# One bias instruction per head, and the keys' mean square on GpSimd, in a four-layer block on eight cores

## The chip, the cores and the metric

The kernel runs on the 8 cores of one Trainium2 chip, each with its own half of one of 4 sequences (256 of 512 rows); nothing is exchanged between them. The metric is the device time of the slowest core in microseconds (us). PE is TensorE, DVE VectorE, ACT ScalarE, POOL GpSimd, SP the queue that issues the loads.

## The reference, cut to what matters

Four layers, one after the other, each added to x: a selective state-space scan over the context, a gated feed-forward (1408 wide), cross-attention with 16 heads of 128, and a mixture of 8 experts. The change lies in the cross-attention, of which this is computed:

```python
def rmsnorm(x, g, eps=1e-5):
    var = jnp.mean(jnp.square(x), axis=-1, keepdims=True)
    return x * jax.lax.rsqrt(var + eps) * g
q = rmsnorm((hidden_states @ Wq).reshape(B, Sq, H, D), gq)
k = rmsnorm((encoder_hidden_states @ Wk).reshape(B, Skv, H, D), gk)
v = (encoder_hidden_states @ Wv).reshape(B, Skv, H, D)
scores = jnp.einsum('bqhd,bkhd->bhqk', q, k) * scale
attn = jax.nn.softmax(scores, axis=-1)
out = jnp.einsum('bhqk,bkhd->bqhd', attn, v)
return out.reshape(B, Sq, H * D) @ Wo
```

## The kernel before, in words

Every engine has its program written out by hand, with semaphores between them. Matrix products run in three passes of a high and a low part: ACT makes the high part as a rounded copy (`..._hi`), DVE or POOL the low part as the difference (`..._lo`). Engines work through their own list in order.

Attention works on pairs of heads, p = 0 to 7, heads a = 2p and b = 2p + 1. A core has 256 query rows (TT = 2 tiles of 128) and 512 keys (ST = 4 tiles). For a pair, PE makes the keys (`keys`, in two halves m = 0 and 1 of two key tiles each, both heads side by side), later turns them (`keys_turned`), makes `queries`, `scores(h)` into one PSUM bank for each tile, turns the probabilities (`turn`), multiplies with the values (`head`), and adds to the output in four banks (`output`). PSUM results of most of these pass through a ring of four banks; DVE's last reading of a bank frees it (`c_free`).

The norm of the keys takes five steps in a half m. ACT squares the keys (`keys_squares`, L772). DVE sums them over 128 columns to four sums per partition (`keys_sums`, L1087), and makes the mean plus epsilon, `c_kms`, of them (L1091). POOL raises it to the power -1/2 (`key_norm`, L554, `c_rk`). DVE multiplies the keys with it (`keys_normed`, L1098, `c_kn`), and PE turns `c_kn`.

The softmax of a head: DVE takes the maximum over the 512 scores for each of the two tiles (L1163), then with two instructions of one column each makes the exponential's bias, minus maximum times the queries' inverse norm (`c_nmax`, L1168). ACT's two exponentials (`softmax`, L830) each wait for their own column. DVE makes the reciprocals of the sums (`sums`, L1175), POOL scales the probabilities (`probs`, L577, `c_p`).

POOL has other work between: the low parts of the attention's weights (`pair_lo`, L384, `c_w`; "K", "Q" and "O" are the keys', queries' and output's weights; "Q" and "O" 1024 columns, "K" 512), the queries' norm (L571), and in pairs 3 to 5 parts of expert 0. In the loop over p its order is: (`split_down` of expert 0 in p = 5), `pair_lo(p+1, "O")`, `probs(2p+1)`, `pair_lo(p+2, "K")`, (part of expert 0), `query_norm(p+1)`, `pair_lo(p+2, "Q")`, `key_norm(p+2, 0)`, `probs(2p+2)`, `key_norm(p+2, 1)`.

DVE's order in the same loop is: `maxima(b)`, `turned_lo(a)` (`c_pT`), `keys_normed(p+1, 1)`, `sums(b)`, `query_lo(p+1)`, `key_lo(p+1, 0)`, `head_lo(a)`, `turned_lo(b)`, `key_lo(p+1, 1)`, `query_squares(p+1)`, `keys_sums(p+2, 0)`, `maxima(b+1)`, `head_lo(b)`, `sums(b+1)`, `keys_normed(p+2, 0)`, `keys_sums(p+2, 1)`, `values_lo(p+1)` (`c_vlo`, L1116). ACT's: `turned_hi(a)`, `softmax(b)`, `query_hi(p+1)`, `key_hi(p+1, 0)`, `head_hi(a)`, `turned_hi(b)`, `key_hi(p+1, 1)`, `pair_hi(p+2, "Q")`, `keys_squares(p+2, 0)`, `head_hi(b)`, `softmax(b+1)`, `keys_squares(p+2, 1)`, `values_hi(p+1)`. PE's: `scores(b)`, `turn(a)`, `queries(p+1)`, `keys_turned(p+1, 0)`, `head(a)`, `turn(b)`, `keys_turned(p+1, 1)`, `query_squares(p+1)`, `keys(p+2, 0)`, `scores(b+1)`, `head(b)`, `keys(p+2, 1)`, `output(p)`.

The keys of pair 0 are made inside the feed-forward (step 7 of 11 on PE, sums and norm after step 7 on DVE and POOL), those of pair 1 between feed-forward and loop.

Of the kernel before, what the change touches and what calls it, by code (L numbers as in the profile page):

```python
# [12 lines left out]
ALU = mybir.AluOpType  # L13
# [6 lines left out]
T = S // HALVES  # L20
TT = T // P
C = 256
ST, DK, CK = S // P, D // P, C // P
EPS = 1e-5
# [16 lines left out]
HD, NH = 128, 16  # L41
# [35 lines left out]
def need(eng, sem, count):  # L77

    if count > 0:
        eng.wait_ge(sem, count)  # L80
# [71 lines left out]
def build(nc, small_in, x_own, x_gate, ctxT_in, in_wT, dtT, ffn_w, down_s, value_w, attn_w, expert_w, out):  # L152
# [18 lines left out]
    minus_half = keep("minus_half", [P, 16])  # L171
# [61 lines left out]
    c_kss = sb("c_kss", [P, ST * 2])  # L233
    c_kms = sb("c_kms", [P, ST * 2])
    c_rk = sb("c_rk", [P, ST * 2])
    c_qms = sb("c_qms", [P, 2 * TT])
    c_rq = sb("c_rq", [P, 2, 2 * TT])
    c_max = sb("c_max", [P, 2, TT])
    c_nmax = sb("c_nmax", [P, 2, TT])
# [123 lines left out]
    def c_done(what):  # L363

        return COUNTED[what] + 1

    def score_bank(h, j):
        return bank[2 + j] if h < NH - 1 else ring_bank(("S", j))
# [28 lines left out]
    with nc.Block() as block:  # L397
# [70 lines left out]
        def _(pool):  # L468
# [81 lines left out]
            ffn_scaled(F_SPLIT)  # L550

            def key_norm(p, m):
                pool.wait_ge(c_kms_s, 2 * p + m + 1)
                nc.gpsimd.tensor_tensor(c_rk[:, m * ST:(m + 1) * ST], c_kms[:, m * ST:(m + 1) * ST], minus_half[:, 0:ST],  # L554
                                        ALU.pow).then_inc(c_rk_s, 1)

            for t in range(FT):
                if F_SPLIT <= t + 2 < FT:
                    ffn_lo(t + 2)
                    if t + 3 < FT:  # L560
                        ffn_scaled(t + 3)
                if t in START_SPLITS and t < FT - 1:
                    pair_lo(pool, *START_SPLITS[t])
                if t == KEYS_AT + 1:
                    for m in range(2):
                        key_norm(0, m)
# [20 lines left out]
            for m in range(2):  # L587
                key_norm(1, m)
# [32 lines left out]
        def _(act):  # L621
# [200 lines left out]

            def softmax(h):
                p, m = divmod(h, 2)
                for j in range(TT):
                    act.wait_ge(c_nmax_s, h * TT + j + 1)
                    if h >= 2:
                        act.wait_ge(c_ring, c_done(("T", h - 2, 1)))
                        act.wait_ge(c_rsum_s, h - 1)
                    nc.scalar.activation(c_p[:, h % 2, j, :], score_bank(h, j)[:, :], ACT.Exp,  # L830
                                         bias=c_nmax[:, h % 2, j:j + 1],
                                         scale=c_rq[:, p % 2, m * TT + j:m * TT + j + 1],
                                         accum_out=c_sum[:, h % 2, j:j + 1]).then_inc(c_exp, 1)
# [24 lines left out]
            for j in range(TT):  # L858
                act.wait_ge(cn.xn, TT + j + 1)
                nc.scalar.activation(x[:, j, :], bank[j][:, :], ACT.Copy).then_inc(f_x, 1)  # L860
            query_hi(0)
            softmax(0)
            pair_hi(1, "O")
            pair_hi(2, "K")
# [72 lines left out]
        def _(dve):  # L937
# [146 lines left out]
            def keys_sums(p, m):  # L1084
                mine = slice(m * ST, (m + 1) * ST)
                dve.wait_ge(c_ksq_s, 2 * p + m + 1)
                nc.vector.reduce_sum(c_kss[:, mine], c_ksq[m].rearrange("p (j d) -> p j d", d=HD), AX_X  # L1087
                                     ).then_inc(c_kss_s, 1)
                dve.wait_ge(c_kss_s, 2 * p + m + 1)
                need(dve, c_rk_s, 2 * (p - 1) + m + 1)  # L1090
                nc.vector.tensor_scalar(c_kms[:, mine], c_kss[:, mine], 1.0 / HD, EPS, ALU.mult, ALU.add  # L1091
                                        ).then_inc(c_kms_s, 1)

            def keys_normed(p, m):
                dve.wait_ge(c_rk_s, 2 * p + m + 1)
# [63 lines left out]
            def maxima(h):  # L1159
                p, m = divmod(h, 2)  # L1160
                for j in range(TT):
                    dve.wait_ge(c_score, h * TT + j + 1)
                    nc.vector.reduce_max(c_max[:, h % 2, j:j + 1], score_bank(h, j)[:, :], AX_X).then_inc(c_max_s, 1)  # L1163
                dve.wait_ge(c_rq_s, p + 1)
                need(dve, c_exp, (h - 1) * TT)
                for j in range(TT):
                    dve.wait_ge(c_max_s, h * TT + j + 1)
                    nc.vector.scalar_tensor_tensor(c_nmax[:, h % 2, j:j + 1], c_max[:, h % 2, j:j + 1], -1.0,  # L1168
                                                   c_rq[:, p % 2, m * TT + j:m * TT + j + 1], ALU.mult, ALU.mult
                                                   ).then_inc(c_nmax_s, 1)  # L1170

            def sums(h):
                dve.wait_ge(c_exp, (h + 1) * TT)
# [24 lines left out]
            for j in range(TT):  # L1198
                row_eps(dve, cn, j, j)
            rows_norm(dve, cn, range(TT), lambda j: bank[j])  # L1200
            keys_sums(1, 0)
            for i in range(2):
                hi, lo = halves_of(c_xT, i)
                ring_lo(("X", i), lo, hi)
            keys_sums(1, 1)
            for m in range(2):
                keys_normed(1, m)
# [526 lines left out]
```

## Time and profile before

| | |
|---|---|
| runs | 459.09 us median of 3 (455.97 to 459.95) |
| profiled execution | 461.14 us, its span 459.3 us on the slowest core (450.1 to 459.3) |
| busy of the span | PE 84%, PE weight loads 69%, DVE 74%, POOL 61%, ACT 56% |
| granted PE clock | 0.916 to 0.947 of full speed over the cores |
| chain that ended last | DVE 35%, PE 35%, issue 12%, ACT 8%, POOL 5%, DMA 4% |

The state-space layer fills the first 138 us, the feed-forward the time to about 205 us, attention that to about 366 us, the experts the rest. Busy shares are means over these. A timeline row gives the start and the duration of an instruction (or of a run of equal ones) and, in brackets, how long its engine had stood idle in front of it and what ended that. An instruction's duration begins when it is issued to its engine, so that it can contain a wait for a path to memory.

### The profile page before, as it was taken

The page shows a single profiled execution, that of the slowest core. Times are in us where ns is not written, and L with a number is a line of the kernel's source. Part 1 is how long each engine was busy: PE and PEld are TensorE (multiplying, and loading weights), DVE is VectorE, ACT ScalarE, POOL GpSimd, SP SyncE. Part 2 cuts the span into 40 slices and gives each one's busy share as a digit, 9 for nine tenths or more (in the row PEclk, how much of TensorE's full clock was granted, in tenths as well). Part 3 has the DMA queues.
Part 4 walks back from the last instruction along what each step waited for, and adds up shares of the span by engine and source line. Part 5 has one row for each costly group of instructions (what it writes and reads, how often), then busy time and mean ns, then how long its engine had stood idle before and what let it go on. Part 6 is the DMA issues. An engine that isn't in the chain of part 4 may idle for free.

```text
span 459.3 us, 6264 instructions; the slowest of 8 cores (450.1 to 459.3 us)
## 1 busy us (share of the span) xinstructions
PE 384.9 (84%) x2236; PEld 317.0 (69%) x2236; DVE 339.2 (74%) x498; ACT 256.0 (56%) x398; POOL 281.5 (61%) x175
## 2 busy tenths in 40 slices
PE   5775687777777978989898988989898889499997
PEld 1323555545525967968798887989787679499995
DVE  1889999999986535777677878777787566955353
ACT  3446477777761535463767568666757547143510
POOL 1565899998913468955565766786772346445440
PEclk9897799999976998999899999989999989888888
DMA  8929300000005264421345123221310012333301
GB/s 207 324 103 300 95 0 1 1 0 1 0 1 194 79 176 147 137 70 30 120 151 202 51 69 94 69 68 49 120 65 0 2 30 109 138 137 137 139 1 46
DMA packets 9103, 42.08 MB, mean 92 GB/s; under 512 B 976, under 2 KB 1104, under 8 KB 7408
## 3 DMA queue, kind: packets, MB, share of 16 engines
q1 hardware_dynamic: 9072, 41.68, 28.1%
q8 instruction: 18, 0.29, 0.3%
q14 instruction: 13, 0.11, 0.1%
HBM read 41.12 MB, written 0.56 MB: 91 GB/s over the span
## 4 chain that ended last, share of the span: by engine, by line
DVE 35%; PE 35%; issue 12%; ACT 8%; POOL 5%; DMA 4%; SPq 1%; DVEq 0%; ACTq 0%; POOLq 0%
PE bank L356 13%; PE bank L1643 8%; DVE state L1038 8%; DMA f_raw<-ffn_w 4%; PE bank L1453 4%; DVE c_kms L1091 2%; DVE y L1026 2%; DVE c_max L1163 2%; DVE c_pT L1105 2%; DVE c_kss L1087 2%; POOL f_w L498 2%; PE bank L1502 2%; PE bank L1559 2%; DVE c_nmax L1168 2%; ACT f_w L634 2%
## 5 line engine op out<-in xcount | busy, mean ns | idle before, releaser
L536 POOL TENSOR_TENSOR drive<-du,Brow 128x1024 f32<-128x1024 f32 (+1 forms) x34 | 75.8, 2266 | 3.4 <-DVE state L1038 1.7
L1038 DVE TENSOR_TENSOR_SCAN state<-bank,drive 128x512 f32<-128x512 f32 x64 | 72.8, 1191 | 0.0
L582 POOL TENSOR_TENSOR e_w<-e_raw,e_w 128x2048 fp32r<-128x2048 f32 (+1 forms) x9 | 40.9, 4540 | 34.7 <-ACT e_w L849 34.7
L713 ACT ACTIVATE bank<-delta,aneg 128x512 f32<-128x512 f32 x64 | 44.1, 692 | 20.9 <-DVE state L1038 19.3
L1643 PE MATMUL bank<-e_xT,e_w 128*128 128x256 f32 x384 | 51.8, 299 | 0.0
L1643 PEld LDWEIGHTS bank<-e_xT,e_w 128*128 128x128 f32 x384 | 51.2, 211 | 0.7
L384 POOL TENSOR_TENSOR c_w<-c_raw,c_w 128x1024 fp32r<-128x1024 f32 (+1 forms) x24 | 48.6, 2027 | 0.0
L577 POOL TENSOR_SCALAR c_p<-c_p,c_rsum 128x512 f32<-128x512 f32 x32 | 22.7, 723 | 31.7 <-DVE c_rsum L1175 31.7
L1453 PE MATMUL bank<-f_xT,f_w 128*128 128x256 f32 x264 | 35.3, 293 | 6.2 <-POOL f_w L498 6.2
L1453 PEld LDWEIGHTS bank<-f_xT,f_w 128*128 128x128 f32 x264 | 33.7, 197 | 9.1 <-POOL f_w L498 8.2
L1423 PE MATMUL bank<-ident,state 128*128 128x128 f32 x128 | 24.3, 295 | 17.3 <-DVE state L1038 17.3
L1423 PEld LDWEIGHTS bank<-ident,state 128*128 128x128 f32 x128 | 14.7, 144 | 33.9 <-DVE state L1038 27.9
L498 POOL TENSOR_TENSOR f_w<-f_raw,f_w 128x512 fp32r<-128x512 f32 x11 | 21.9, 1995 | 25.6 <-ACT f_w L634 25.6
L830 ACT ACTIVATE c_p<-bank,c_nmax,c_rq 128x512 f32<-128x512 f32 x32 | 24.7, 777 | 19.9 <-DVE c_nmax L1168 19.9
L356 PE MATMUL bank<-e_w,e_hs 128*128 128x512 f32 x96 | 27.5, 446 | 6.3 <-DVE e_hs L1276 6.3
L849 ACT ACTIVATE e_w<-e_raw 128x3072 fp32r<-128x3072 f32 (+1 forms) x10 | 22.6, 2256 | 10.3 <-PE bank L356 9.2
L356 PEld LDWEIGHTS bank<-e_w,e_hs 128*128 128x128 f32 x96 | 20.9, 225 | 10.6 <-DVE e_hs L1276 6.5
L1394 PE MATMUL bank<-v_w_first,ctxT 128*128 128x256 f32 x96 | 24.8, 405 | 3.8 <-ACT c_vraw L704 3.8
L356 PE MATMUL bank<-c_pT,c_vhi 128*128 128x256 f32 x120 | 23.8, 297 | 2.0 <-DVE c_pT L1105 2.0
L356 PE MATMUL bank<-c_w,c_ctx 128*128 128x256 f32 x192 | 25.4, 282 | 0.0
L1528 PE MATMUL bank<-c_xT,c_w 128*128 128x256 f32 x192 | 25.2, 286 | 0.0
L356 PE MATMUL bank<-c_k,c_q 128*128 128x512 f32 x96 | 24.9, 394 | 0.2 <-DVE c_q L1105 0.2
(187 smaller groups left out, 914.4 us busy)
## 6 DMA issues: line engine op xcount, KB each, us to landing
e_raw<-expert_w SPq DMA_DIRECT2D x8, 1536.0 KB, 8.2
f_raw<-ffn_w SPq DMA_DIRECT2D x11, 768.0 KB, 5.1
c_raw<-attn_w SPq DMA_DIRECT2D x16, 512.0 KB, 3.9
Brow<-B_rows SPq DMA_DIRECT2D x4, 1024.0 KB, 10.3
c_raw<-attn_w SPq DMA_DIRECT2D x8, 256.0 KB, 3.2
v_w_first<-value_w SPq DMA_DIRECT2D x1, 1536.0 KB, 16.2
state<-x_gate SPq DMA_DIRECT2D x1, 1024.0 KB, 11.0
ctxT<-ctxT SPq DMA_DIRECT2D x2, 256.0 KB, 3.8
```

What stands on the lines that cost most here:

```text
L356: i = nc.tensor.matmul(o, a, m, start=(n == 0), stop=(n == len(steps) - 1))
L384: eng.tensor_tensor(c_w[:, p % 2, 1, at:to], c_raw[:, at:to], c_w[:, p % 2, 0, at:to].bitcast(F32), ALU.subtract).then_inc(c_wlo[w], 1)
L498: nc.gpsimd.tensor_tensor(f_w[:, t % F_SPLIT, 1, 0], f_raw[:, t % F_RAW, 0], f_w[:, t % F_SPLIT, 0, 0].bitcast(F32), ALU.subtract).then_in ...
L536: nc.gpsimd.tensor_tensor(drive[:, n % 2, tiles], du[:, tiles, :], bc(Brow[:, n, :].unsqueeze(1), [P, tiles.stop - tiles.start, S]), ALU.m ...
L582: nc.gpsimd.tensor_tensor(e_w[e % E_SPLIT][:, 1, first:last], e_raw[:, e % E_RAW, first:last], e_w[e % E_SPLIT][:, 0, first:last].bitcast( ...
L713: nc.scalar.activation(bank[t][:, :], delta[:, t, :], ACT.Exp, scale=aneg[:, t * NS + n:t * NS + n + 1]).then_inc(a_decay, 1)
L1038: nc.vector.tensor_tensor_scan(state[:, n % 2, t, :], bank[t][:, :], drive[:, n % 2, t, :], 0.0, ALU.mult, ALU.add).then_inc(a_scan, 1)
L1394: last = nc.tensor.matmul(o[:, j * HW:(j + 1) * HW], ctxT[:, k, tile:tile + P], v_weight(p, k), start=(k == 0), stop=(k == CK - 1))
L1423: i = nc.tensor.transpose(bank[STATE_BANK + j][:, t * P:(t + 1) * P], state[:, n % 2, t, T + j * P:T + (j + 1) * P], ident[:, :])
L1453: i = nc.tensor.matmul(bank[4 + 2 * (t % 2) + which][:, 0:T], f_w[:, t % F_SPLIT, w, which, k * P:(k + 1) * P], f_xT[:, v, k, :], start=(n ...
L1528: i = nc.tensor.matmul(o[:, m * T:(m + 1) * T], weight(p, WQ, k * HW + m * HD, HD)[w], c_xT[:, v, k, :], start=(n == 0), stop=(n == len(ST ...
L1643: last = nc.tensor.matmul(bank[4 + 2 * (e % 2) + which][:, i * T:(i + 1) * T], e_w[e % E_SPLIT][:, w, which, k * EI + i * P:k * EI + (i + ...
```

## The change

DVE no longer makes `c_kms`; POOL makes it itself in `key_norm`, from `c_kss`, directly in front of the power, with a wait for its own result between the two. DVE's two `c_nmax` instructions of a head become one over both columns, which waits for both maxima; `c_nmax_s` counts heads in place of tiles, and ACT waits once for a head, ahead of both exponentials. No data and no other order changes.

```diff
             def key_norm(p, m):
+                mine = slice(m * ST, (m + 1) * ST)
+                pool.wait_ge(c_kss_s, 2 * p + m + 1)
+                nc.gpsimd.tensor_scalar(c_kms[:, mine], c_kss[:, mine], 1.0 / HD, EPS, ALU.mult, ALU.add).then_inc(c_kms_s, 1)
                 pool.wait_ge(c_kms_s, 2 * p + m + 1)
-                nc.gpsimd.tensor_tensor(c_rk[:, m * ST:(m + 1) * ST], c_kms[:, m * ST:(m + 1) * ST], minus_half[:, 0:ST],
-                                        ALU.pow).then_inc(c_rk_s, 1)
+                nc.gpsimd.tensor_tensor(c_rk[:, mine], c_kms[:, mine], minus_half[:, 0:ST], ALU.pow).then_inc(c_rk_s, 1)
...
             def softmax(h):
                 p, m = divmod(h, 2)
+                act.wait_ge(c_nmax_s, h + 1)
+                if h >= 2:
+                    act.wait_ge(c_ring, c_done(("T", h - 2, 1)))
+                    act.wait_ge(c_rsum_s, h - 1)
                 for j in range(TT):
-                    act.wait_ge(c_nmax_s, h * TT + j + 1)
-                    if h >= 2:
-                        act.wait_ge(c_ring, c_done(("T", h - 2, 1)))
-                        act.wait_ge(c_rsum_s, h - 1)
...
             def keys_sums(p, m):
                 mine = slice(m * ST, (m + 1) * ST)
                 dve.wait_ge(c_ksq_s, 2 * p + m + 1)
+                need(dve, c_kms_s, 2 * (p - 1) + m + 1)
                 nc.vector.reduce_sum(c_kss[:, mine], c_ksq[m].rearrange("p (j d) -> p j d", d=HD), AX_X
                                      ).then_inc(c_kss_s, 1)
-                dve.wait_ge(c_kss_s, 2 * p + m + 1)
-                need(dve, c_rk_s, 2 * (p - 1) + m + 1)
-                nc.vector.tensor_scalar(c_kms[:, mine], c_kss[:, mine], 1.0 / HD, EPS, ALU.mult, ALU.add
-                                        ).then_inc(c_kms_s, 1)
...
                 need(dve, c_exp, (h - 1) * TT)
-                for j in range(TT):
-                    dve.wait_ge(c_max_s, h * TT + j + 1)
-                    nc.vector.scalar_tensor_tensor(c_nmax[:, h % 2, j:j + 1], c_max[:, h % 2, j:j + 1], -1.0,
-                                                   c_rq[:, p % 2, m * TT + j:m * TT + j + 1], ALU.mult, ALU.mult
-                                                   ).then_inc(c_nmax_s, 1)
+                dve.wait_ge(c_max_s, (h + 1) * TT)
+                nc.vector.scalar_tensor_tensor(c_nmax[:, h % 2, :], c_max[:, h % 2, :], -1.0,
+                                               c_rq[:, p % 2, m * TT:(m + 1) * TT], ALU.mult, ALU.mult).then_inc(c_nmax_s, 1)
```

## Rows read from the trace of the kernel before

**Rows 1.** The page, section 4: the chain that ended last, by engine, by line.

```profile
DVE 35%; PE 35%; issue 12%; ACT 8%; POOL 5%; DMA 4%; SPq 1%; DVEq 0%; ACTq 0%; POOLq 0%
PE bank L356 13%; PE bank L1643 8%; DVE state L1038 8%; DMA f_raw<-ffn_w 4%; PE bank L1453 4%; DVE c_kms L1091 2%; DVE y L1026 2%; DVE c_max L1163 2%; DVE c_pT L1105 2%; DVE c_kss L1087 2%; POOL f_w L498 2%; PE bank L1502 2%; PE bank L1559 2%; DVE c_nmax L1168 2%; ACT f_w L634 2%
```

**Rows 2.** PE's waits, 213 to 372 us: us in total, times, longest.

```profile
PE bank L1502 <- DVE c_kn L1098: 10.5, 6, 1.9
```

**Rows 3.** Windows: busy us (count) of PE, PEld, DVE, ACT, POOL; clock, DMA, GB/s.

```profile
252.50:272.20 19.70, 17.91 (x130) 16.53 (x129) 15.84 (x27) 13.04 (x25) 12.62 (x11) 1.00 0.23 72
```

**Rows 4.** Timeline, PE, one pair: start us, us, what, count, idle before it.

```profile
251.71 1.56 PE L356 MATMUL bank<-c_k,c_q 128*128 128x512 f32 x6
...
258.72 1.52 PE L356 MATMUL bank<-c_k,c_q 128*128 128x512 f32 x6
...
260.87 3.11 PE L1528 MATMUL bank<-c_xT,c_w 128*128 128x256 f32 x24
265.77 0.63 PE L1502 MATMUL bank<-ident,c_kn 128*128 128x128 f32 x4 [1.79 <-DVE c_kn L1098]
```

**Rows 5.** Timeline, DVE, the same pair.

```profile
253.27 1.49 DVE L1091 TENSOR_SCALAR c_kms<-c_kss 128x4 f32<-128x4 f32 x1
254.67 1.28 DVE L1163 TENSOR_REDUCE c_max<-bank 128x1 f32<-128x512 f32 x2
255.87 0.27 DVE L1168 SCALAR_TENSOR_TENSOR c_nmax<-c_max,c_rq 128x1 f32<-128x1 f32 x2
...
259.12 0.25 DVE L1091 TENSOR_SCALAR c_kms<-c_kss 128x4 f32<-128x4 f32 x1
259.27 1.22 DVE L1116 TENSOR_TENSOR c_vlo<-c_vraw,c_vhi 128x1024 fp32r<-128x1024 f32 x1
260.41 1.27 DVE L1163 TENSOR_REDUCE c_max<-bank 128x1 f32<-128x512 f32 x2
261.61 2.22 DVE L1168 SCALAR_TENSOR_TENSOR c_nmax<-c_max,c_rq 128x1 f32<-128x1 f32 x2
```

**Rows 6.** Timeline, ACT, the same pair.

```profile
254.80 0.48 ACT L766 ACTIVATE c_o<-bank,gains 128x256 fp32r<-128x256 f32 x1 [2.28 <-PE bank L356]
256.05 0.78 ACT L830 ACTIVATE c_p<-bank,c_nmax,c_rq 128x512 f32<-128x512 f32 x1 [0.78 <-DVE c_nmax L1168]
```

**Rows 7.** Timeline, POOL, the same pair.

```profile
252.34 2.40 POOL L384 TENSOR_TENSOR c_w<-c_raw,c_w 128x1024 fp32r<-128x1024 f32 x1
254.84 1.01 POOL L554 TENSOR_TENSOR c_rk<-c_kms,minus_half 128x4 f32<-128x4 f32 x1
257.98 1.36 POOL L577 TENSOR_SCALAR c_p<-c_p,c_rsum 128x512 f32<-128x512 f32 x2 [2.14 <-DVE c_rsum L1175]
259.45 1.91 POOL L554 TENSOR_TENSOR c_rk<-c_kms,minus_half 128x4 f32<-128x4 f32 x1
261.34 2.40 POOL L384 TENSOR_TENSOR c_w<-c_raw,c_w 128x1024 fp32r<-128x1024 f32 x1
```

**Rows 8.** Timeline, POOL, the start: a small instruction that waits for another.

```profile
9.00 0.28 POOL L478 TENSOR_TENSOR gqk<-small 128x1 f32<-128x1 f32 x1 [7.41 <-DMA small<-small]
9.38 0.30 POOL L480 TENSOR_SCALAR gqk<-gqk 128x1 f32<-128x1 f32 x1
```

**Rows 9.** Timeline, feed-forward: a DVE instruction between two of POOL.

```profile
187.54 2.41 POOL L384 TENSOR_TENSOR c_w<-c_raw,c_w 128x1024 fp32r<-128x1024 f32 x1
187.60 2.63 DVE L1127 TENSOR_TENSOR f_hs<-f_h,f_hs 128x256 fp32r<-128x256 f32 x1 [0.49 <-ACT f_hs L794]
...
189.90 1.48 POOL L498 TENSOR_TENSOR f_w<-f_raw,f_w 128x512 fp32r<-128x512 f32 x1
```

**Rows 10.** Timeline, feed-forward: a DVE instruction beside POOL's powers.

```profile
193.72 1.99 POOL L554 TENSOR_TENSOR c_rk<-c_kms,minus_half 128x4 f32<-128x4 f32 x2
194.27 0.17 DVE L1091 TENSOR_SCALAR c_kms<-c_kss 128x4 f32<-128x4 f32 x1
```

**Rows 11.** The instructions of L1091: duration ns min/median/max, first and last start.

```profile
L1091 DVE TENSOR_SCALAR c_kms<-c_kss x16: 170/256/1601, 193.1 to 339.6; 128x4 f32<-128x4 f32 x16
```

## The prediction

> **What bounds the kernel now.** I first read the page's chain of work that ended last: DVE and PE hold 35% of it each, and `c_kms` of L1091, a scaling of four numbers per partition, holds 2%, as does `c_nmax` of L1168 [rows 1]. Both lines belong to attention, so the next view was what PE waited for there: 10.5 us in 6 waits before `keys_turned` (L1502), each ended by `c_kn` on DVE, the longest 1.9 us [rows 2]. The windows give one steady pair of heads: 19.70 us long, PE busy 17.91 us, its clock granted in full [rows 3]. So PE stands still once in a pair, for 1.79 us [rows 4], and a pair can't become shorter than about 17.9 us by an edit that leaves PE's work alone. Whatever the change gives, it gives through that one wait, six times.
>
> The timelines of this pair say where the wait comes from. On DVE `c_kn` stands behind `c_pT`, and that behind `c_nmax` of head b, which starts at 261.61 and is over only at 263.83, two instructions of 0.14 us each when nothing is in their way (0.27 for two at 255.87) [rows 5]. On GpSimd `c_w` of "O" runs from 261.34 to 263.74 [rows 7]. `c_nmax` ends with it. The first `c_kms` of the pair is the same: 1.49 us, ended at 254.76, where `c_w` of "Q" ends at 254.74; unhindered it takes 0.17 [rows 5, 7, 11]. A DVE instruction whose tensors all lie in SBUF waits while GpSimd's `c_w` runs.
>
> **The change, part by part** (times are of the pair of [rows 4 to 7]).
>
> *First half, `c_kms` leaves DVE.* The scores of head b+1 start at 251.71 and take 1.56, so they are there at 253.27, when `c_kms` starts [rows 4, 5]. The two maxima (1.28, PSUM in, not held) can start there and end at 254.5 in place of 255.95. `c_nmax` then meets the end of `c_w` at 254.74 and is done by 254.9. ScalarE is in order: `head_hi` runs 254.80 to 255.28 [rows 6] and waits for PE, which doesn't move. So the exponentials start at 255.21, not at 256.05: 0.84 us earlier. This is worth nothing on PE by itself; it moves what follows: reciprocals, `c_p` on GpSimd (257.98), `c_vlo` (259.27).
>
> *GpSimd's new instruction.* For a `tensor_scalar` on four numbers GpSimd has no row. The nearest is one number: 0.30 us, and 0.10 from the end of one to the start of the next that waits for it [rows 8]. I take 0.40 for both; the upper end is 0.7, as for being caught once behind a DVE instruction of some 0.3 us. In the first half it lies in GpSimd's idle time before 257.1: `c_w` ends at 254.74, plus 0.40 and a power of 1.01 [rows 7] makes 256.15, and the first `c_kn` comes at 257.0. Cost nothing.
>
> *Second half, the race.* DVE holds the path for `c_vlo` once `c_p` ends, at 258.50 now (259.34 less 0.84), so `c_vlo` ends at 259.63 (in place of 260.49) [rows 5, 7]. Why it goes ahead of the new instruction: a DVE instruction that already waits goes in between two of GpSimd's; `f_hs`, waiting since 187.60, ended at 190.23, inside the next GpSimd instruction that starts at 189.90 [rows 9]. Removing the second `c_kms` (0.25) gives DVE nothing here, as `c_vlo` waits for `c_p` anyway. Now GpSimd. Before: the power, already issued, ended 0.87 after `c_vlo` and `c_w` started at +0.85 (261.34). After: the mean ends about +0.14 (0.30 less what of it lies ahead of its read, as the power's 1.01 became 0.87), +0.10, +1.01: `c_w` starts at +1.23, that is 260.86. DVE: its second maximum waits for the scores of head b, which PE ends at 258.72 + 1.52 = 260.24 [rows 4]; 0.7 for the maximum, 0.03 for waiting for its own result (which the single instruction must, where the first of two did not): `c_nmax` at 260.97. GpSimd is ahead by 0.11. At 187.54 it was ahead of `f_hs` by 0.06 and held it for its whole 2.41 us [rows 9]. So `c_nmax` **still loses**, and is freed when `c_w` ends, at 260.86 + 2.40 = 263.26 instead of 263.74. Gain 0.48 us per pair, straight into PE's wait (1.79 to 1.31). The power itself holds nobody: `c_kms` at 194.27 took its 0.17 in the middle of two powers that run from 193.72 to 195.71 [rows 10].
>
> The Trainium skill's page "SBUF — State Buffer", section "SBUF: two separate sides", says that the pair of ports shared by VectorE and GpSimd is locked for a full instruction. For `c_w` the trace agrees (2.22 us for 0.27 of work); for the power it doesn't, by the row at 194.27. By the rule `f_hs` of the feed-forward's last steps, which falls among the first powers, would wait up to 1.01 once, and the sum would be up to 457.2 instead of 456.2.
>
> *One `c_nmax` for two.* It takes 0.14 us off DVE per head and puts 0.03 to 0.10 onto the way to the first exponential. In the second half DVE is held anyway. Zero; ends: 16 heads by 0.1, 1.6 us either way. ScalarE's fewer waits: zero.
>
> *Pair 0 in the feed-forward and pair 1 ahead of the loop.* DVE loses a 0.17 (least of 16 [rows 11]), GpSimd's queue gets 0.40 twice each, with `f_w` behind it. Zero; 0.8 earlier to 0.8 later.
>
> **Sum:** 6 pairs by 0.48 = 2.9 us. The profiled execution took 461.14 (span 459.3), and would take 458.2; that execution is 2.05 above the median of 459.09, so I forecast **456.2** for the median.
>
> **Rivals.**
> *W, DVE wins the race.* The 0.11 us is less than I know of the mean's price. If mean and wait cost 0.55 in place of 0.40, or the scores are there 0.15 earlier, `c_nmax` is done at 261.1, `c_pT` and `c_kn` by about 263.3, and PE's queries end at 260.87 + 3.11 = 263.98: PE doesn't wait any more. Five pairs gain their wait whole (10.5 less the longest, 1.9 = 8.6); the pair in which GpSimd has an expert's instruction of 2.4 us in front of `c_w` gains 0.5, since its `c_p` is then late. 9.1 us: 450.0. For it: if the exponentials came no earlier, DVE would ask at +1.22 against +1.23. Against it: the row at 187.54. A mixture of pairs lies between, around 453.
> *S, the queue of GpSimd.* If the exponentials gain less than 0.38 us (`c_nmax` of the first half held by the mean and the power rather than going in between, or `head_hi` later) and the race is lost, `c_w` of "O" starts at +1.23 instead of +0.85 and every pair is 0.38 longer: 2.3 us, 461.4. It decides from an equal shift of 0.38 on. Against it: 0.84 is read from rows whose ends meet within 0.02.
> *N, nothing arrives.* The change removes work, but the same `c_w` holds `c_nmax` to the same moment, because `c_w` is tied to something that I took as moved. 459.1.
>
> **How the numbers follow.** Chances: the forecast 0.45, W 0.33, a mixture 0.09, N 0.06, S 0.07. The forecast's own range is 454.5 to 457.7 (unknown terms, not all on one side). The range for 8 in 10 must take in W: 449.2 to 458.8; what is left out is S, half of N and the low tail of W. One per cent, 4.6 us, is about what can be told from no change. Faster by more than that (below 454.5): W, most of the mixture, a little of the forecast, 0.44. Within: 0.52. Slower (above 463.7): only S with a mean twice as dear, 0.04.
>
> **What would show it.** Exponentials of the even heads directly behind `head_hi` (gap 0.78 gone): the first half. `c_vlo` directly behind `c_p`, the mean only after `c_vlo`. Then `c_nmax` of the odd heads: still about 2.2 us long, six times, and 7.5 us of PE's wait left at L1502: forecast; 0.14 long and that wait under 1 us: W. A mean of more than 0.4 us on GpSimd when free would upset the race; a `c_nmax` held by the power would upset my reading of the row at 194.27; a lower granted clock in the pairs would take part of either gain back (PE is never far from bound).

## The result and the profile after

The changed kernel takes 451.13 us (median of 4 runs, 450.55 to 451.67) against 457.85 us for the kernel before in the same sessions: a ratio of 0.9863, 95% interval 0.9825 to 0.9900. It is 1.4% faster. 456.2 us was forecast; the time lies in the range of 449.2 to 458.8, 5 us under the point, and outside the forecast's own range of 454.5 to 457.7. The profiled execution took 451.02 us, its span 449.2 us on the slowest core.

The chain that ended last, by engine and by line (the page, section 4), answers to [rows 1]:

```profile
PE 40%; DVE 26%; POOL 10%; issue 8%; ACT 8%; DMA 4%; POOLq 1%; SPq 1%; DVEq 0%; ACTq 0%
PE bank L356 18%; DVE state L1040 7%; PE bank L1640 6%; DMA f_raw<-ffn_w 4%; PE bank L1577 4%; POOL f_w L498 3%; POOL f_raw L492 2%; DVE c_max L1162 2%; DVE c_pT L1104 2%; DVE y L1028 2%; ACT f_w L636 2%; PE bank L1450 2%; ACT e_w L851 2%; 
```

DVE has gone from 35% to 26%, `c_kms` and `c_nmax` have left the list, and POOL, which makes the mean now, has 10% in place of 5%. PE's waits in attention answer to [rows 2]:

```profile
PE bank L1499 <- DVE c_kn L1097: 5.4, 6, 1.0
```

Still six waits, and the longest is 1.0 us in place of 1.9. The timelines of the pair that answers to [rows 4 to 7], engine by engine: start us, us, what, and in brackets the idle time before:

```profile
256.29 1.53 PE L356 MATMUL bank<-c_k,c_q 128*128 128x512 f32 x6
...
262.59 0.63 PE L1499 MATMUL bank<-ident,c_kn 128*128 128x128 f32 x4 [1.03 <-DVE c_kn L1097]
...
281.55 0.63 PE L1499 MATMUL bank<-ident,c_kn 128*128 128x128 f32 x4 [1.02 <-DVE c_kn L1097]
...
252.37 0.48 ACT L768 ACTIVATE c_o<-bank,gains 128x256 fp32r<-128x256 f32 x1 [2.61 <-PE bank L356]
252.74 0.77 ACT L832 ACTIVATE c_p<-bank,c_nmax,c_rq 128x512 f32<-128x512 f32 x1
...
255.84 1.27 DVE L1115 TENSOR_TENSOR c_vlo<-c_vraw,c_vhi 128x1024 fp32r<-128x1024 f32 x1
257.17 1.38 DVE L1162 TENSOR_REDUCE c_max<-bank 128x1 f32<-128x512 f32 x2
258.69 1.96 DVE L1166 SCALAR_TENSOR_TENSOR c_nmax<-c_max,c_rq 128x2 f32<-128x2 f32 x1
...
251.69 0.19 POOL L555 TENSOR_SCALAR c_kms<-c_kss 128x4 f32<-128x4 f32 x1
...
254.66 1.38 POOL L579 TENSOR_SCALAR c_p<-c_p,c_rsum 128x512 f32<-128x512 f32 x2 [1.70 <-DVE c_rsum L1172]
256.13 1.04 POOL L555 TENSOR_SCALAR c_kms<-c_kss 128x4 f32<-128x4 f32 x1
257.25 1.01 POOL L557 TENSOR_TENSOR c_rk<-c_kms,minus_half 128x4 f32<-128x4 f32 x1
258.23 2.40 POOL L384 TENSOR_TENSOR c_w<-c_raw,c_w 128x1024 fp32r<-128x1024 f32 x1
```

The two pairs are compared from the moment at which PE starts head b's scores: S, 258.72 before and 256.29 after. The exponential of the even head follows `head_hi` without a gap and begins at S - 3.55 (before S - 2.67). `c_vlo` ends at S + 0.82 (before S + 1.77), the new mean stands blocked behind it for 1.04 us in place of 0.19, and ends 0.06 after it. `c_w` begins at S + 1.94 (before S + 2.62). `c_nmax` is asked for at S + 2.40 and is held until `c_w` ends: it **loses the race**, as forecast. It is free at S + 4.36 (before S + 5.11), 0.75 us earlier, and PE's wait is 1.03 us in place of 1.79. A pair takes 18.96 us (262.59 to 281.55) instead of 19.70.

The whole kernel by stage, in medians over the 8 cores; the marks are the first and the last `key_lo` on DVE (L1110 before, L1109 after), which lie in the last steps of the feed-forward and in pair 6's pass of the loop:

| kernel | to the first `key_lo` | loop, first to last `key_lo` | rest, with the experts |
|---|---|---|---|
| before | 202.4 | 145.6 | 108.3 |
| after | 202.0 | 140.3 | 106.5 |
| after, profiled again | 201.8 | 139.3 | 105.1 |

In these executions 5 to 6 us lie in the attention loop and 2 to 3 us in the experts, whose program wasn't touched. Not all of it is the change. In the loop the medians contain PE's clock: before, it fell once on five of the eight cores (loop 145.5 to 145.6 us) and twice on core 1 (146.7), and stayed at 1.00 on cores 2 and 3 (144.2 and 144.0); in the second execution of the changed kernel it stayed at 1.00 on all eight (139.2 to 139.4). These windows (busy us and counts of PE, PEld, DVE, ACT, POOL; granted clock, DMA share, GB/s) take in the loop of the kernel before on core 2, then that of the changed kernel on core 0:

```profile
203.30:347.50 144.20, 131.41 (x926) 119.27 (x926) 114.13 (x202) 97.02 (x178) 94.27 (x74) 1.00 0.27 90
```

```profile
203.50:342.70 139.20, 131.19 (x926) 119.13 (x925) 104.44 (x173) 96.92 (x177) 96.70 (x88) 1.00 0.28 93
```

At an equal clock the change takes 4.8 us off the loop (144.1 to 139.3), of which six pairs by 0.75 are 4.5. The other 1.4 of the 6.3 us is one fall of the clock, which the kernel before had on most cores and the second execution of the changed kernel on none; in the first execution of the changed kernel it fell all the same on cores 4 to 7 (loop 140.3 to 140.5).

In the experts it is PE's clock too. The windows are of the kernel before, then of the changed kernel profiled again:

```profile
410.00:435.00 25.00, 25.00 (x154) 23.41 (x154) 12.26 (x14) 9.79 (x8) 15.21 (x3) 0.81 0.35 127
```

```profile
410.00:435.00 25.00, 24.91 (x167) 22.80 (x166) 14.50 (x17) 9.18 (x8) 16.27 (x3) 0.93 0.27 104
```

Before, on core 1, the granted clock was 0.81 in this stretch and stayed so to the end; it is 0.93 here after, on core 0, with 167 multiplications in place of 154, and full from 422 us on. No run shows that this came with the change. In the kernel before the rest already lies between 104.2 us (core 4, clock 1.00) and 110.2 us (core 0), and the run below with one bias instruction, which is slower than the kernel before, has a rest of 104.7. Timed beside the kernel before in one session, the change gains 6.2 us (456.38 to 450.16), and the loop's 6.3 leave nothing for the experts.

### The profile page after: what moved, and what is told of

The parts are those of the page before. It is cut to its first block, busy times and chain, and to the rows that moved or that the text cites. A ratio compares the mean times of both kernels' runs of the same rounds, so it can differ in the third digit from the quotient of the medians.

```text
span 449.2 us, 6234 instructions; the slowest of 8 cores (446.9 to 449.2 us)
## 1 busy us (share of the span) xinstructions
PE 382.4 (85%) x2236; PEld 312.5 (70%) x2236; DVE 327.5 (73%) x466; ACT 255.4 (57%) x398; POOL 283.5 (63%) x191
## 4 chain that ended last, share of the span: by engine, by line
PE 40%; DVE 26%; POOL 10%; issue 8%; ACT 8%; DMA 4%; POOLq 1%; SPq 1%; DVEq 0%; ACTq 0%
PE bank L356 18%; DVE state L1040 7%; PE bank L1640 6%; DMA f_raw<-ffn_w 4%; PE bank L1577 4%; POOL f_w L498 3%; POOL f_raw L492 2%; DVE c_max L1162 2%; DVE c_pT L1104 2%; DVE y L1028 2%; ACT f_w L636 2%; PE bank L1450 2%; ACT e_w L851 2%; PE bank L1499 2%; PE bank L1556 2%
## 5 line engine op out<-in xcount | busy, mean ns | idle before, releaser
L1640 PE MATMUL bank<-e_xT,e_w 128*128 128x256 f32 x384 | 50.3, 293 | 0.4 <-POOL e_w L584 0.4
L1640 PEld LDWEIGHTS bank<-e_xT,e_w 128*128 128x128 f32 x384 | 49.3, 202 | 1.9 <-POOL e_w L584 1.5
L1450 PE MATMUL bank<-f_xT,f_w 128*128 128x256 f32 x264 | 34.0, 285 | 6.7 <-POOL f_w L498 6.7
L1450 PEld LDWEIGHTS bank<-f_xT,f_w 128*128 128x128 f32 x264 | 32.0, 188 | 10.2 <-POOL f_w L498 9.6
L356 PE MATMUL bank<-e_w,e_hs 128*128 128x512 f32 x96 | 25.8, 424 | 6.3 <-DVE e_hs L1273 6.3
L1391 PE MATMUL bank<-v_w_first,ctxT 128*128 128x256 f32 x96 | 26.4, 424 | 4.0 <-ACT c_vraw L706 4.0
L356 PEld LDWEIGHTS bank<-e_w,e_hs 128*128 128x128 f32 x96 | 19.4, 208 | 10.6 <-DVE e_hs L1273 6.5
```

Source lines behind the costliest of these rows:

```text
L356: i = nc.tensor.matmul(o, a, m, start=(n == 0), stop=(n == len(steps) - 1))
L1391: last = nc.tensor.matmul(o[:, j * HW:(j + 1) * HW], ctxT[:, k, tile:tile + P], v_weight(p, k), start=(k == 0), stop=(k == CK - 1))
L1450: i = nc.tensor.matmul(bank[4 + 2 * (t % 2) + which][:, 0:T], f_w[:, t % F_SPLIT, w, which, k * P:(k + 1) * P], f_xT[:, v, k, :], start=(n ...
L1640: last = nc.tensor.matmul(bank[4 + 2 * (e % 2) + which][:, i * T:(i + 1) * T], e_w[e % E_SPLIT][:, w, which, k * EI + i * P:k * EI + (i + ...
```

## The experiments

Each was timed in 5 rounds against the kernel before on the same chip, in three sessions on three chips: the change again, the runs with only one of its two parts and the one with pair 0; the two orders and the runs with more means; the split moved, the experts later and the two runs with one half. The kernel before took 456.38, 460.23 and 455.64 us in them. Beside the ratio stands the loop, first to last `key_lo`, median of the cores: all cores of a kernel agree in it within some 0.5 us, but for those in which PE's clock fell inside attention, and it doesn't contain the experts' clock. Where "before" stands beside a loop, it is the median of 145.6; at a full clock it is 144.1. "The change" is the changed kernel.

**The change again.** 

> The changed kernel as it is, timed once more beside the others. Theory (the gain is one wait of PE in six pairs, 10.5 us before and 5.4 us after, plus a little ahead of the loop): 0.985 to 0.989 of the kernel before, PE's wait for c_kn at keys_turned 5 to 6 us in all. Rival (part of the first difference was luck in the granted clock): nearer to 0.990, with the same waits.

Measured: 0.9854 (0.9813 to 0.9895), 450.16 us, the waits 6.1 us in 6 (10.8 us in 6 in the kernel before, on the cores whose clock stayed full). The change is good for 1.4 to 1.5%, and its loop of 139.3 us is the reference below.

**One bias instruction, nothing else.** On VectorE `keys_sums` is as before; the edit is the second half of the change alone.

```diff
-                for j in range(TT):
-                    dve.wait_ge(c_max_s, h * TT + j + 1)
...
+                dve.wait_ge(c_max_s, (h + 1) * TT)
+                nc.vector.scalar_tensor_tensor(c_nmax[:, h % 2, :], c_max[:, h % 2, :], -1.0, ...)
```

> The bias in one instruction per head, the keys' mean square left on VectorE. Theory (the moved mean brings the whole gain; the bias instruction of the odd heads is held by GpSimd's c_w to the same moment, whether it is one or two): within 0.5 us of the kernel before, the odd heads' c_nmax still about 2.1 us long, PE's wait for c_kn 10 to 11 us. Rival (the merged instruction brings its part, 0.14 us a head less on VectorE): 1 to 2 us faster.

Measured: **1.0063** (1.0037 to 1.0090), slower; loop 149.8 us, 4.2 longer than before, PE's wait 12.1 us. Neither the theory nor the rival: the single instruction costs. DVE and PE in one pair:

```profile
254.19 1.27 DVE L1163 TENSOR_REDUCE c_max<-bank 128x1 f32<-128x512 f32 x2
255.60 0.16 DVE L1167 SCALAR_TENSOR_TENSOR c_nmax<-c_max,c_rq 128x2 f32<-128x2 f32 x1
...
265.45 0.63 PE L1500 MATMUL bank<-ident,c_kn 128*128 128x128 f32 x4 [2.03 <-DVE c_kn L1098]
```

The maxima end at 255.46 and `c_nmax` starts at 255.60, 0.14 later. In the kernel before the first of two starts 0.08 before that end (254.67 + 1.28 = 255.95 against 255.87 [rows 5]), since it needs only the first maximum, which has long been there. The wait for one's own last result costs 0.22 us in all, and here it stands ahead of the exponentials with nothing to hide it: PE's wait goes from 1.79 to 2.03.

That is not all of the 4.2 us. In the kernel before, at a granted clock of 1.00, the `c_kn` waits lie 19.7 us apart; one of core 1's five periods lasts 21.28 (305.21 to 326.49), at a clock of 0.92. Here three of the five periods last 19.88 (+0.18, the longer wait) and two last 21.38 and 21.43, both at 0.92. So about 1.1 us of the loop are the wait, six times, and some 3 us are PE's clock, which fell in two pairs more than in the kernel before. That it fell because the wait had grown to 2.0 us fits the time order, but no run here separates the two.

**The mean on GpSimd, nothing else.** The complement: two bias instructions as before.

```diff
+                nc.gpsimd.tensor_scalar(c_kms[:, mine], c_kss[:, mine], 1.0 / HD, EPS, ALU.mult, ALU.add).then_inc(c_kms_s, 1)
...
-                nc.vector.tensor_scalar(c_kms[:, mine], c_kss[:, mine], 1.0 / HD, EPS, ALU.mult, ALU.add
```

> The mean square on GpSimd, the bias still in two instructions per head. Theory: as the whole change, 0.985 to 0.989 of the kernel before, PE's wait for c_kn about 5.4 us. The first of the two bias instructions doesn't wait for its own engine's last result, so it is asked for about 0.1 us earlier, 0.3 us behind c_w instead of 0.46: it still loses. Rival (one instruction is needed, because the second column comes too late): slower than the whole change by 1 us or more. Third way (the earlier question wins against c_w): PE's wait gone, 5 us faster than the whole change.

Measured: 0.9853 (0.9812 to 0.9894), loop 139.6 us. The whole gain, as expected. The race in this kernel, DVE, POOL and PE:

```profile
258.15 2.27 DVE L1167 SCALAR_TENSOR_TENSOR c_nmax<-c_max,c_rq 128x1 f32<-128x1 f32 x2
...
257.94 2.40 POOL L384 TENSOR_TENSOR c_w<-c_raw,c_w 128x1024 fp32r<-128x1024 f32 x1
...
262.37 0.63 PE L1501 MATMUL bank<-ident,c_kn 128*128 128x128 f32 x4 [1.12 <-DVE c_kn L1097]
```

It is lost by 0.21 us here and by 0.46 in the change, which makes no difference. What the single instruction then gives is 0.08 us a pair behind the release (1.12 to 1.03), and 0.3 us in the loop; with `head_hi` in front of the exponentials its 0.22 us are hidden.

**Pair 0's mean left on VectorE.**

```diff
+                if p:
+                    pool.wait_ge(c_kss_s, 2 * p + m + 1)
+                    nc.gpsimd.tensor_scalar(...)
```

> The whole change, but for pair 0, whose keys are made inside the feed-forward, the mean stays on VectorE. Theory (the feed-forward owes its 1.5 us to VectorE's freed 0.7 us there): 0.7 to 1.5 us slower than the whole change, c_q of pair 0 about 1 us later. Rival (that difference is the clock or another core's trace): same time as the whole change within 0.5 us.

Measured: 0.9842 (0.9794 to 0.9889), 449.40 against 450.16 us; the first `key_lo` at 201.2 us (median) against 201.8. The rival: what I had taken for a gain in the feed-forward was one core's trace beside another's. There is no price or gain of the moved mean there that these runs can tell from zero.

**Only the first half's mean moved** (m = 0 on GpSimd, m = 1 on VectorE with a semaphore of its own).

```diff
+                if m == 0:
                     nc.gpsimd.tensor_scalar(...)
...
+                if m != 0:
+                    nc.vector.tensor_scalar(c_kms[:, mine], c_kss[:, mine], 1.0 / HD, EPS, ALU.mult, ALU.add).then_inc(c_kms_v, 1)
```

> The change with the mean on GpSimd only in the first half of a pair (m = 0), the second half's on VectorE as before; one bias instruction. Theory (the whole gain comes from the exponentials of the even heads, 0.84 us earlier, which pulls c_vlo and with it c_w forward; the second half's mean on GpSimd only puts c_w 0.25 us later): PE's wait for c_kn about 0.8 us a pair, 1 to 1.5 us faster than the whole change. Rival (VectorE must lose both): slower than the whole change.

Measured: 0.9832 (0.9811 to 0.9855), loop 138.0 us, 1.3 shorter than the change's; PE's wait 0.8 us a pair. DVE and POOL:

```profile
254.79 1.21 DVE L1125 TENSOR_TENSOR c_vlo<-c_vraw,c_vhi 128x1024 fp32r<-128x1024 f32 x1
...
257.52 1.75 DVE L1176 SCALAR_TENSOR_TENSOR c_nmax<-c_max,c_rq 128x2 f32<-128x2 f32 x1
...
256.86 2.39 POOL L385 TENSOR_TENSOR c_w<-c_raw,c_w 128x1024 fp32r<-128x1024 f32 x1
```

`c_w` starts 0.86 after `c_vlo`'s end (254.79 + 1.21), in the change 1.12 after it (258.23 against 257.11). This half of the change brings everything, and more than the whole.

**Only the second half's mean moved**, the same with m = 1 and m = 0 exchanged.

> The reverse: only the second half's mean (m = 1) on GpSimd, one bias instruction. Theory (rival S of the prediction: without the earlier exponentials GpSimd's longer queue starts c_w later and the race is still lost, by about 0.2 us): PE's wait for c_kn 2.2 to 2.4 us a pair, 1 to 2 us slower than the bias instruction alone, 4 us slower than the kernel before. Rival (c_w comes late enough for c_nmax to win): the wait gone, 10 us faster than the kernel before.

Measured: **1.0085** (1.0062 to 1.0108), loop 150.8 us on cores 0 to 3, PE's wait on core 0 13.1 us in six. Rival S of the prediction took place here, with the clock's share again: two periods of 21.5 us beside three of 20.1. DVE, POOL and PE of core 0:

```profile
258.35 2.19 DVE L1176 SCALAR_TENSOR_TENSOR c_nmax<-c_max,c_rq 128x2 f32<-128x2 f32 x1
...
258.13 2.39 POOL L385 TENSOR_TENSOR c_w<-c_raw,c_w 128x1024 fp32r<-128x1024 f32 x1
...
262.48 1.08 PE L1509 MATMUL bank<-ident,c_kn 128*128 128x128 f32 x4 [2.17 <-DVE c_kn L1107]
```

GpSimd's longer queue starts `c_w` later, but not late enough: 0.22 us ahead of `c_nmax`. Against the run with one bias instruction alone, which differs only in where this mean is made, a period at full clock is 0.2 us longer (20.07 for 19.88), half of the 0.38 that S had. In this execution the clock of cores 4 and 5 was 0.81 up to about 310 us and that of cores 6 and 7 from there on, which is why the rows and the loop are of the others.

**One mean more, three means more.** In front of each power the scaling is done again into a tile that nobody reads, `range(1)` or `range(3)` times:

```diff
+                for i in range(3):
+                    pool.wait_ge(c_kms_s, (2 * p + m) * 4 + i + 1)
+                    nc.gpsimd.tensor_scalar(c_spare[:, mine], c_kms[:, mine], 1.0, EPS, ALU.mult, ALU.add).then_inc(c_kms_s, 1)
```

> The changed kernel with the mean's instruction once more on GpSimd (into a tile that nobody reads), 0.19 + 0.08 us in front of each power. Theory (c_nmax is asked for 0.46 us after c_w begins and is freed with its end): it still comes 0.19 us too late, is freed 0.27 us later, PE's wait 1.3 us a pair: 1.6 us slower than the changed kernel. Rival (GpSimd's small instructions cost nothing): same as the changed kernel.

> The changed kernel with three such instructions more, 0.8 us in front of each power. Theory (a race): c_w now begins 0.35 us after c_nmax is asked for, c_nmax is 0.16 us long, PE's wait for c_kn is gone and the kernel is 4 to 6 us faster than the changed one, though GpSimd does more. Rival (a dearer queue is a dearer queue): 3 to 5 us slower than the changed kernel.

Measured: one more, 0.9920 (0.9889 to 0.9950), loop 141.2 us, 1.9 longer than the change's, PE's wait 7.9 us in six. Three more, 0.9821 (0.9785 to 0.9858), loop 134.6 us, 4.7 *shorter* than the change's, with almost 9 us more of work on GpSimd (292.2 us busy against 283.5). The race is won, DVE and POOL:

```profile
260.01 0.16 DVE L1170 SCALAR_TENSOR_TENSOR c_nmax<-c_max,c_rq 128x2 f32<-128x2 f32 x1
...
259.40 1.02 POOL L561 TENSOR_TENSOR c_rk<-c_kms,minus_half 128x4 f32<-128x4 f32 x1
260.39 2.41 POOL L385 TENSOR_TENSOR c_w<-c_raw,c_w 128x1024 fp32r<-128x1024 f32 x1
```

`c_nmax` takes its 0.16 us before `c_w` starts. The time falls off a cliff with the price of an instruction that does nothing: +0.28 us makes a pair longer, +0.83 us shorter. That is what a race looks like. The whole kernel gains less than the loop: timed in one session, three more take 452.14 us where one more takes 456.29, 4.1 us less for 6.6 in the loop, and against the change itself (0.9854, another session) the intervals of the ratios overlap. The idle scalings cost something ahead of the loop, where the first `key_lo` starts at 204.6 us (median) in place of 201.8, and in the experts the clock was lower than with one more (a rest of 109.2 us for 104.8).

**The order fixed.** GpSimd waits for the odd head's `c_nmax` before `c_w` of "O" (and before the expert's split in pair 5), first in the changed kernel:

```diff
                 more = p + 2 < NP
+                pool.wait_ge(c_nmax_s, 2 * p + 2)
                 if p - 1 == EXPERT_AT[-1]:
```

> The changed kernel with one wait more: in each pair GpSimd starts on pair_lo of O (and in pair 5 on the expert's split in front of it) only when the odd head's c_nmax is done. Theory (what is left of PE's wait, 1.02 us a pair, is c_nmax held by that c_w; GpSimd has room): c_nmax 0.16 us long in all pairs, no wait of PE for c_kn; also pair 0's wait for c_pT (1.7 us) goes; in pair 5, where 4.8 us of GpSimd's work now come before c_p of head b, PE waits some 1.7 us at turn instead. 5 to 7 us faster than the changed kernel, ratio about 0.972. Rival (GpSimd is the bound behind it: c_w and c_p 0.6 us later in each pair hold up turn): no faster than the changed kernel, PE's wait moved to L1556.

and in the kernel before, where it reads `(2 * p + 2) * TT`:

> The kernel before (mean on VectorE, two bias instructions) with the same wait of GpSimd for c_nmax in front of pair_lo of O. Theory (the collision of c_nmax with c_w is the whole of PE's wait, and the two instructions on VectorE matter only in that they decide when it comes): 8 to 10 us faster than the kernel before, ratio about 0.979, so faster than the change itself; PE's wait for c_kn gone. Rival (VectorE's own work is on the path: the mean's 1.74 us a pair must go first): at most 4 us faster, with 1 us or more of PE's wait for c_kn left in each pair.

Measured: 0.9786 (0.9743 to 0.9829) with the change, loop 133.4 us; 0.9790 (0.9752 to 0.9828) **without any of the change**, loop 135.3 us, 10.3 us less than before, 8.8 at an equal clock. PE's waits, the first two rows with the change, the last two without:

```profile
PE bank L1557 <- POOL c_p L579: 3.2, 4, 1.9
PE bank L356 <- DVE c_pT L1105: 0.7, 2, 0.4
```

```profile
PE bank L1560 <- POOL c_p L577: 3.4, 4, 2.1
PE bank L1503 <- DVE c_kn L1099: 0.3, 1, 0.3
```

The wait for `c_kn` is gone in the one and down to 0.3 us in the other. The collision was all of that wait; VectorE's 1.74 us of `c_kms` in a pair only set its hour. On a core with a full clock the kernel before had waits of 10.8 us for `c_kn`, 2.0 for `c_pT` and 0.8 for `c_p`; with the order alone they are 0.3, 0.7 and 3.4, which is 9.2 us less for the 8.8 of the loop. What is late next is `c_p` of head b in pair 5, behind the expert's split. The two ratios of the change and of the change with the order, from different sessions, differ by 3.1 us (0.9854 and 0.9786): about half of the 6 us that the loop gained. The rest behind the loop is 108.7 us with the order and 105.1 with the change alone, at clocks of 0.81 and 0.93 to 1.00; the next runs take that up.

**The split moved out of the way.**

```diff
-                if p - 1 == EXPERT_AT[-1]:
-                    pool.wait_ge(e_whi, 3)
-                    split_down(nc.gpsimd, 0)
                 pair_lo(pool, p + 1, "O")
                 probs(2 * p + 1)
+                if not more:
+                    pool.wait_ge(e_whi, 3)
+                    split_down(nc.gpsimd, 0)
```

> As the run with the change and the order, and the expert's split that stood in front of pair_lo of O in pair 5 goes behind c_p of head b in pair 6, where GpSimd is idle. Theory (that split is the whole of the wait at turn, 1.9 us in pair 5): the attention loop 1.5 to 2 us shorter than with the order alone (131.5 us from the first to the last key_lo instead of 133.3), PE's wait for c_p under 1.5 us; the end of the kernel moves by as much only if the experts keep their clock. Rival (expert 2's load, which waits for this split, comes late): the experts start with a wait for a load and the gain is lost.

Measured: **0.9693** (0.9671 to 0.9714), 441.74 us: faster than both kernels, 14 us under the one before. Loop 131.5 us, 1.9 shorter, PE's waits for `c_p` 1.3 us. The ratio improves by more than the 1.9 us; the rest is 104.8 us here at a clock of 1.00, against 108.7, on another chip:

```profile
PE bank L1556 <- POOL c_p L579: 1.3, 3, 0.6
```

**The experts begun later.** Two powers over 16 spare numbers are put in front of the last layer norm's power, in the kernel with the change and the order.

```diff
+            pool.wait_ge(en.veps, 1)
+            for i in range(2):
+                nc.gpsimd.tensor_tensor(spare[:, 1 + i], spare[:, 0], minus_half[:, :], ALU.pow)
             norm_pool(pool, en, range(TT))
```

> The kernel with the change and the order, with 5.5 us of GpSimd's powers on spare numbers in front of the last layer norm's power, so that the experts begin that much later and everything ahead of them is unchanged. With the change alone PE's granted clock in the experts came back to full at about 420 us, with the order as well it stayed at 0.81 to the end and 4 us of the 6 gained in attention were lost. Theory A (the clock in the experts hangs on what PE did before them, and shifts or fresh idle time change it by chance): any result from 1 to 7 us slower than without the powers. Theory B (it is a plain consequence of how full attention was): 5 to 6 us slower, clock 0.81 as before.

Measured: 0.9903 (0.9883 to 0.9923), PE's wait at the layer norm 8.2 us in place of 2.4. Windows 410 to 435 us of the kernels with the order, with the order and the later split, and with the later experts:

```profile
410.00:435.00 25.00, 25.00 (x159) 23.64 (x159) 11.60 (x13) 8.69 (x8) 12.01 (x3) 0.81 0.18 65
```

```profile
410.00:435.00 25.00, 24.82 (x168) 22.52 (x167) 14.11 (x16) 6.96 (x8) 11.21 (x2) 1.00 0.14 58
```

```profile
410.00:435.00 25.00, 24.84 (x175) 22.75 (x173) 14.26 (x15) 10.74 (x9) 16.80 (x3) 1.00 0.35 127
```

The clock was full with the delay, where theory B had 0.81: the rest after the last `key_lo` is 110.6 us, of which 5.8 are the delay, so 104.8 in place of 108.7. But the delay needn't be the reason. This run was on another chip than the one with the order alone, and there the kernels without any delay had the same clock and the same rest: the later split (1.00, 104.8) and the first half's mean moved (1.00, 104.8). The profiled spans differ by 2.8 us (449.7 against 446.9). The timed ratios, taken in different sessions, differ by 1.2%, about 5 us; with the intervals of the two that leaves 3 to 8, and they compare two chips. Within one execution of the kernel with the order the two cases stand side by side: cores 2 and 3 had their clock at 1.00 in this stretch and a rest of 103.5 us, the other six at 0.81 and 107.9 to 109.4 us. What decides between them is **left open**: no kernel with and without the delay was profiled on one chip. The 4 us are more than half of what the change itself brought.

## Why the prediction was right, and where it was off

The main steps were right: one wait a pair, an earlier first half, a race still lost, and a gain passed on to PE. The time lay in the stated range for another reason. The forecast's own range, 454.5 to 457.7, did not hold 451.13; the wider one did because it had to take in rival W, and W did not happen. That part was luck. 6.7 us were gained (4.6 to 8.0 by the interval) where 2.9 were forecast. The attention loop accounts for 4.8 of them at an equal clock; one fall of the clock in the loop, 1.4 us, which most cores of the kernel before had, was in no term of the sum. The point also stood on a median of 459.09 us for the kernel before, which with one more run is 457.85.

- **The bound, PE's one wait in a pair, six times:** right. Its wait went from 1.79 to 1.03 us, the rest of a pair stayed. The kernel with the order alone shows that nothing else stood close behind that wait: 10.5 us of it gone (10.8 to 0.3), and 8.8 us off the loop at an equal clock, in which 2.6 us of new waits for `c_p` are already paid.
- **First half, 0.84 us earlier, hidden behind `head_hi`:** right, measured 0.88 (S - 2.67 to S - 3.55). The two runs with one half moved show that this step carries the gain: with it 0.9832, without it 1.0085.
- **"A DVE instruction whose tensors all lie in SBUF waits while GpSimd's `c_w` runs":** too wide. The sum over the squares reads and writes SBUF too, and runs its usual 0.69 us inside the `c_w` that holds `c_kms` (252.34 to 254.74 [rows 7]). No term of the sum hung on it:

```profile
252.55 0.69 DVE L1087 TENSOR_REDUCE c_kss<-ctxT 128x4 f32<-128x512 f32 x1 [1.27 <-ACT ctxT L772]
```

- **`c_vlo` ahead of the mean:** right; the mean took 1.04 us, blocked.
- **The mean's price, 0.30 + 0.10:** too high. Four numbers took 0.19 us and the next instruction came 0.08 later; the row of one number was no floor. `c_w` therefore started 1.12 after `c_vlo`, not 1.23, and `c_vlo` itself ended 0.09 nearer to S than I had it.
- **The race, lost by 0.11:** the outcome was right, the margin was not: 0.46. 0.20 of the miss is `c_w` earlier (S + 1.94 for S + 2.14), 0.15 is `c_nmax` later (S + 2.40 for S + 2.25), most of that because waiting for its own result costs DVE 0.14 us behind the maxima and not 0.03. I had read the 0.03 from a sum and the scaling behind it.
- **The gain of a pair, the term that was mis-sized:** 0.48 forecast, 0.75 measured. 0.20 is the cheaper mean and the earlier `c_vlo`, the rest the one instruction in place of two behind the release, which I had put at zero.
- **One `c_nmax` for two, zero:** right for the change as a whole (0.3 us in the loop), for a reason that I did not give: `head_hi` hides its 0.22 us. Without that cover it costs 0.6%, the clock's share included.
- **Pair 0 and pair 1, zero:** right within what can be told.
- **Not in the sum at all:** PE's clock. One fall inside the loop is worth 1.4 us, and the experts' stretch some 4 us between 0.81 and full. The first belongs to what was gained here; for the second no run shows that the change moved it.
- **Rival W** did not happen in the change; put there by order, it takes 8.8 us off the loop without the change and 10.7 with it (144.1 to 135.3 and to 133.4, at an equal clock), where its price was 9.1 (pair 0's wait for `c_pT` goes as well). **Rival S** is the run with the second half alone, with 2.3 us forecast, and 2.8 to 4.9 measured (the interval of 1.0085 times the time before), most of them the bias instruction's own wait and the clock: beside the run with one bias instruction the longer queue costs 0.2 us a pair, 1.1 in all, where S had 0.38 a pair.
- **The rule of the page.** In the kernel with three means more, `c_nmax` ran its 0.16 us from 260.01 on, inside a GpSimd power that went from 259.40 to 260.42. The Trainium skill's "SBUF — State Buffer", section "SBUF: two separate sides", has the shared ports locked for the whole instruction. The trace agrees for `c_w` and for the mean behind `c_vlo` (1.04 us for 0.19), and speaks against it for the power, as the row at 194.27 did [rows 10].

## What to carry to other kernels

When two engines ask for the same path, find who asks first and by how much, before costing what is removed: here a tiny instruction held for 2 us was the whole of PE's wait, and taking work off its engine moved it by 0.75 us where one wait on the other engine freed it. A long instruction with slack belongs behind the short one that PE waits for, and the order should be written down with a semaphore, not left to a margin of 0.2 us. Merging two small instructions puts the wait for the engine's own last result onto the path; look whether something covers it.

## What I had not expected of the hardware

- More work made attention shorter: 48 idle scalings on GpSimd (0.28 us each with their wait) took 4.7 us off its loop, 16 of them added 1.9. Timed together, the kernel with 48 was 4.1 us faster than the one with 16.
- Two DVE instructions that depend on each other: 0.14 us from the maxima's end to the start of `c_nmax`, against 0.03 from a sum to the scaling that reads it (252.55 + 0.69 to 253.27 in the kernel before). The pair of maxima was recorded as two, so that the gap follows the second; the cause isn't known.
- An untouched stage differs by about 4 us between the cores of one execution, by the granted clock: 0.81 over 40 us, or 1.00 (2.4 GHz).
```profile
core 4: us, PE busy (x) PEld busy (x) DVE busy (x) ACT busy (x) POOL busy (x), PEclk, DMA share, GB/s
...
410.00:435.00 25.00, 24.54 (x175) 22.59 (x174) 14.31 (x15) 11.37 (x8) 15.78 (x4) 1.00 0.35 127
...
core 6: us, PE busy (x) PEld busy (x) DVE busy (x) ACT busy (x) POOL busy (x), PEclk, DMA share, GB/s
...
410.00:435.00 25.00, 25.00 (x163) 23.81 (x163) 12.06 (x14) 11.37 (x8) 13.54 (x4) 0.81 0.34 127
```

